# The second attention's plan is reordered; a late tile is transposed and its own columns selected by one matmul

### What does this kernel compute?

```python
x = x + attn_a(layernorm(x))   # 32 heads of 8, rope, causal
x = x + ffn(layernorm(x))      # silu(gate) * up, 256 -> 1024 -> 256
x = x + attn_b(layernorm(x))   # 16 heads of 16, biases, causal
x = x + ffn(layernorm(x))
# attn_b, x is (2, 1024, 256) float32:
Q = (X @ Wq.T + bq).reshape(B, S, H, d) * scale ; K likewise ; V without scale
scores = where(causal, einsum('bqhd,bkhd->bhqk', Q, K), -inf)
out = einsum('bhqk,bkhd->bqhd', softmax(scores), V) ; return out @ Wo.T + bo
```

### Which lines change?

The plan puts the pieces behind the last D in another order. A new piece J projects the keys of tiles 4 and 5 ahead of tiles 6 and 7, and K then projects those of the other two tiles into the same bank, which J holds until then. Three pairs of scores of group 1 stand ahead of the first T instead of one. G and M of groups 1 to 3 move into the middle of the group before, and O moves from the fourth T of the next group to the third. For every tile, the transpose and the selection become one float32 matmul per 128 features, of 160 columns, against the identity and the select matrix side by side.

```diff
--- before.py
+++ after.py
@@ -187,38 +187,36 @@
     beside_down = [("K", 0, 0), ("Q", 0, 0), ("V", 0, 0), ("q", 0, 0)] + spread_keys(0, 0)
     beside_down += [("D", 0, 0), ("K", 0, 1), ("Q", 0, 1), ("V", 0, 1), ("N", 0, 4)] + pairs(0, EARLY_MB)
     beside_down += [("D", 0, 1), ("X", 0, 4), ("q", 0, 1)] + spread_keys(0, 1)
-    beside_down += [("N", 0, 5), ("D", 0, 2), ("V", 0, 2), ("X", 0, 5)] + pairs(1, EARLY_MB) + [("N", 0, 6), ("D", 0, 3), ("X", 0, 6)]
-    rest = [("V", 0, 3)] + pairs(2, EARLY_MB) + [("N", 0, 7), ("X", 0, 7), ("Q", 1, 0), ("K", 1, 0)] + pairs(3, EARLY_MB)[:1]
-    rest += [("q", 1, 0), ("Q", 1, 1)] + pairs(3, EARLY_MB)[1:]
+    beside_down += [("N", 0, 5), ("D", 0, 2), ("V", 0, 2), ("X", 0, 5)] + pairs(1, EARLY_MB) + [("N", 0, 6), ("D", 0, 3)]
+    early = pairs(2, EARLY_MB) + pairs(3, EARLY_MB)
     late = [pairs(g, LATE_MB) for g in range(GROUPS_B)]
-    rest += spread_keys(1, 0)[:2] + late[0][:1] + [("q", 1, 1), ("K", 1, 1)] + late[0][1:2] + spread_keys(1, 0)[2:] + late[0][2:]
-    rest += [("G", 0, 0)] + late[1][:1] + [("M", 0, 0)]
-    last = spread_keys(1, 1)
-    extra = {(0, 0): last[:2], (0, 1): [("V", 0, 4), ("V", 0, 5)], (0, 3): [("V", 0, 6), ("V", 0, 7)], (0, 5): last[2:],
-             (1, 4): [("R", 0, 0)], (1, 6): [("R", 0, 1)]}
+    keys = [spread_keys(1, f) for f in range(HALVES)]
+
+    rest = early[:1] + [("X", 0, 6), ("V", 0, 3), ("J", 1, 0), ("N", 0, 7), ("X", 0, 7), ("J", 1, 1)] + early[1:2]
+    rest += [("Q", 1, 0), ("Q", 1, 1), ("K", 1, 0), ("q", 1, 0)] + early[2:3] + [("K", 1, 1), ("q", 1, 1)] + early[3:]
+    rest += late[0][:1] + keys[0][:1] + late[0][1:2] + keys[0][1:2] + late[1][:1] + keys[0][2:3] + late[1][1:2]
+    rest += late[0][2:3] + keys[0][3:] + late[0][3:] + [("G", 0, 0)] + late[1][2:3] + [("M", 0, 0)]
+    after = {(0, 0): keys[1][:1] + late[1][3:], (0, 1): [("V", 0, 4), ("V", 0, 5), ("G", 0, 1)] + late[2][:1],
+             (0, 2): keys[1][1:2], (0, 3): late[2][1:2] + [("V", 0, 6), ("V", 0, 7)], (0, 4): keys[1][2:3] + [("M", 0, 1)],
+             (0, 5): keys[1][3:] + late[2][2:3], (0, 7): late[2][3:],
+             (1, 0): [("G", 0, 2)], (1, 1): late[3][:1], (1, 2): late[3][1:2], (1, 3): [("M", 0, 2)], (1, 4): late[3][2:3],
+             (1, 6): late[3][3:], (1, 7): [("G", 0, 3)],
+             (2, 1): [("M", 0, 3)], (2, 4): [("R", 0, 0)], (2, 6): [("R", 0, 1)]}
     pieces = 2 * J_PAIRS
     for g in range(GROUPS_B):
-        more = (late[g + 1][1:] if g + 1 < GROUPS_B else [])
         for j in range(pieces):
             rest.append(("T", g, j))
-            rest += extra.get((g, j), [])
             before, j2 = divmod(g * pieces + j - 2, pieces)
             if before >= 0 and j2 % 2 == 0:
                 rest.append(("Z", before, j2 // 2))
             before, j2 = divmod(g * pieces + j - 3, pieces)
+            rest += after.get((g, j), [])
             if before >= 0 and j2 % 2 == 0:
                 rest.append(("W", before, j2 // 2))
-            if more and j % 2 == 0:
-                rest.append(more.pop(0))
-                if not more:
-                    rest.append(("G", 0, g + 1))
             if j == 1 and g > 0:
                 rest.append(("C", 0, g - 1))
-            if j == 3 and g > 0:
+            if j == 2 and g > 0:
                 rest.append(("O", 0, g - 1))
-            if j == 7 and g + 1 < GROUPS_B:
-                rest += late[g + 2][:1] if g + 2 < GROUPS_B else []
-                rest.append(("M", 0, g + 1))
     g = GROUPS_B - 1
     rest += [("Z", g, J_PAIRS - 1), ("W", g, J_PAIRS - 1), ("C", 0, g), ("O", 0, g)]
     return beside_down, rest
@@ -235,15 +233,23 @@
 
 def banks_b():
 
-    banks, before, user = {}, {}, {}
+    banks, before, user, held = {}, {}, {}, []
     at, ring = 0, (0, 1)
     for piece in ORDER_B:
-        if piece[0] in "XKQkqVRSMO":
-            n = 2 if piece[0] == "S" else 1
-            banks[piece] = [ring[(at + i) % len(ring)] for i in range(n)]
-            at += n
+        if piece[0] == "K" and piece[1] == 1:
+            banks[piece], before[piece] = banks["J", 1, piece[2]], []
+            user[banks[piece][0]] = piece
+            held.remove(banks[piece][0])
+        elif piece[0] in "XJKQkqVRSMO":
+            banks[piece] = []
+            while len(banks[piece]) < (2 if piece[0] == "S" else 1):
+                if ring[at % len(ring)] not in held:
+                    banks[piece].append(ring[at % len(ring)])
+                at += 1
+            if piece[0] == "J":
+                held += banks[piece]
             before[piece] = [user.get(b) for b in banks[piece]]
-            user.update({b: piece for b in banks[piece]})
+            user.update({b: ("K", 1, piece[2]) if piece[0] == "J" else piece for b in banks[piece]})
         if piece == FIRST_X[-1]:
             at, ring = 2, tuple(range(6))
         if piece == ("M", 0, 0):
@@ -294,9 +300,10 @@
         ones_rows = sb("ones_rows", [P, 1])
         bias_out = sb("bias_out", [P, DIM])
         rope_sb = sb("rope_sb", [P, TILES, 2 * DA])
-        ident = sb("ident", [P, P])
+        ident_own = sb("ident_own", [P, P + OWN_ROWS])
+        ident = ident_own[:, 0:P]
         ident_b = sb("ident_b", [P, P], BF16)
-        select = sb("select", [P, OWN_ROWS])
+        select = ident_own[:, P:P + OWN_ROWS]
         mask_rows = sb("mask_rows", [P, NT])
         mask_cols_f = sb("mask_cols_f", [P, OWN_ROWS])
         cap = sb("cap", [P, OWN_ROWS])
@@ -640,12 +647,12 @@
 
             def copy_xT_b(t):
                 bank, slot = BANKS_B["X", 0, t][0], t % CHUNK
+                both = PS[:, bank, 0:KC * (P + OWN_ROWS)].rearrange("p (k t) -> p k t", k=KC)
                 act.wait_ge(qb.xt_ready, t + 1)
                 nc.scalar.activation(xnT_b[t // CHUNK][:, :, slot * P:(slot + 1) * P],
-                                     PS[:, bank, 0:DIM].rearrange("p (k t) -> p k t", k=KC),
-                                     ACT.Copy).then_inc(qb.xnT_ready, 1)
+                                     both[:, :, 0:P], ACT.Copy).then_inc(qb.xnT_ready, 1)
                 nc.scalar.activation(xnT_own[:, :, t * OWN_ROWS:(t + 1) * OWN_ROWS],
-                                     PS[:, bank, DIM:DIM + KC * OWN_ROWS].rearrange("p (k t) -> p k t", k=KC),
+                                     both[:, :, P:P + OWN_ROWS],
                                      ACT.Copy).then_inc(qb.own_T_ready, 1)
 
             def part0(q, u, part, heads):
@@ -1279,10 +1286,8 @@
                 bank = BANKS_B["X", 0, t][0]
                 pe.wait_ge(q.xn_ready, t + 1)
                 for k in range(KC):
-                    nc.tensor.transpose(PS[:, bank, k * P:(k + 1) * P], xn[:, t % CHUNK, k * P:(k + 1) * P], ident[:, :])
-                for k in range(KC):
-                    last = nc.tensor.matmul(PS[:, bank, DIM + k * OWN_ROWS:DIM + (k + 1) * OWN_ROWS],
-                                            xn[:, t % CHUNK, k * P:(k + 1) * P], select[:, :], start=True, stop=True)
+                    last = nc.tensor.matmul(PS[:, bank, k * (P + OWN_ROWS):(k + 1) * (P + OWN_ROWS)],
+                                            xn[:, t % CHUNK, k * P:(k + 1) * P], ident_own[:, :], start=True, stop=True)
                 last.then_inc(q.xt_ready, 1)
 
             def transpose_parts(q, u):
@@ -1538,16 +1543,19 @@
                 def project(piece):
 
                     kind, c, f = piece
-                    if kind == "K":
-                        wait(pe, q.xnT_ready, CHUNK * (c + 1))
-                        src, col, n = [xnT_b[c][:, k, :] for k in range(KC)], DIM + f * P, NT
+                    if kind == "Q":
+                        wait(pe, q.own_T_ready, CHUNK * (c + 1))
+                        src, col, cols = [xnT_own[:, k, c * P:(c + 1) * P] for k in range(KC)], f * P, slice(0, P)
                     else:
-                        wait(pe, q.own_T_ready, CHUNK * (c + 1))
-                        src, col, n = [xnT_own[:, k, c * P:(c + 1) * P] for k in range(KC)], f * P, P
+                        tiles = {"J": (0, 2), "K": (2 * c, CHUNK)}[kind]
+                        cols = slice(tiles[0] * P, tiles[1] * P)
+                        wait(pe, q.xnT_ready, CHUNK * c + tiles[1])
+                        src, col = [xnT_b[c][:, k, cols] for k in range(KC)], DIM + f * P
                     for k in range(KC):
-                        last = nc.tensor.matmul(PS[:, BANKS_B[piece][0], 0:n], w_qkv_b[:, k, col:col + P], src[k],
+                        last = nc.tensor.matmul(PS[:, BANKS_B[piece][0], cols], w_qkv_b[:, k, col:col + P], src[k],
                                                 start=(k == 0), stop=(k == KC - 1))
-                    last.then_inc(q.split_in, 1)
+                    if kind != "J":
+                        last.then_inc(q.split_in, 1)
 
                 def picked(kind, i):
                     return pick[:, kind, i, :, :, :].rearrange("p a b d -> p (a b d)")
@@ -1649,13 +1657,13 @@
                 pe.wait_ge(s_in.pick, 1 + 6)
```

(4 more changed lines are left out.)

### What does the profiler show before the change?

The page is one execution under the profiler, slowest core; times in us unless marked ns, Lnnn a source line. Parts: engine busy times, 40 slices in busy tenths (PEclk is TensorE's granted clock), DMA queues, the critical chain, the costliest instruction groups (busy, mean ns, idle before and its releaser), DMA issues.

```text
span 519.7 us, 8697 instructions; the slowest of 8 cores (513.5 to 519.7 us)
## 1 busy us (share of the span) xinstructions
PE 447.2 (86%) x2960; PEld 246.3 (47%) x2984; DVE 347.5 (67%) x1129; ACT 265.2 (51%) x420; POOL 84.0 (16%) x113
## 2 busy tenths in 40 slices
PE   0775769899999999999999999999989796887787
PEld 0441222333333333333332358798868554544487
DVE  2686878999999999999992164643535646765333
ACT  2472415467676767667677753513553134435332
POOL 9400020041412314150403012000000000000000
PEclk9996788999999999999999999989989977978879
DMA  6223100102020201002000000000000000000000
GB/s 185 75 83 119 59 23 0 39 22 60 11 73 2 75 9 56 26 23 59 3 2 3 0 2 1 0 1 0 1 1 1 1 1 0 1 2 1 1 1 21
DMA packets 16603, 13.57 MB, mean 26 GB/s; under 512 B 3888, under 2 KB 15152, under 8 KB 16560
## 3 DMA queue, kind: packets, MB, share of 16 engines
q1 hardware_dynamic: 15248, 12.56, 8.0%
q10 hardware_dynamic: 1312, 0.46, 0.3%
HBM read 10.46 MB, written 2.36 MB: 25 GB/s over the span
## 4 chain that ended last, share of the span: by engine, by line
PE 63%; DVE 17%; issue 8%; ACT 6%; DMA 4%; SPq 0%; ACTq 0%; DVEq 0%
PE PS L1477 16%; PE PS L1384 11%; PE PS L1351 9%; PE PS L1368 8%; DVE mx L982 5%; DVE masked L976 3%; PE PS L1548 2%; DMA w_qkv_a<-in_w_qkv_a 2%; PE PS L1637 2%; PE PS L1392 2%; PE PS L1623 2%; PE PS L1435 1%; PE PS L1593 1%; PE PS L1577 1%; ACT work L714 1%
## 5 line engine op out<-in xcount | busy, mean ns | idle before, releaser
L714 ACT ACTIVATE work<-PS 128x1024 f32<-128x1024 f32 (+1 forms) x192 | 146.9, 811 | 85.0 <-PE PS L1368 83.8
L976 DVE CUSTOM_DVE_ANT_0 masked<-PS,mask_wide 128x128 bf16<-128x128 f32 (+3 forms) x256 | 112.9, 485 | 14.7 <-PE PS L1351 13.1
L1351 PE MATMUL PS<-KT,QT 96*128 96x512 bf16 (+3 forms) x384 | 110.5, 347 | 8.4 <-DVE mx L982 3.5
L1368 PE MATMUL PS<-QT,KT 128*128 128x512 bf16 (+3 forms) x360 | 87.4, 329 | 5.5 <-DMA QT<-mT 2.3
L982 DVE TENSOR_REDUCE mx<-PS 128x1 f32<-128x512 f32 x128 | 83.1, 684 | 8.0 <-PE PS L1351 7.8
L1384 PE MATMUL PS<-work,V 128*32 128x512 f32 (+3 forms) x768 | 82.9, 505 | 0.6 <-POOL work L604 0.3
L604 POOL TENSOR_SCALAR_AFFINE_SELECT work<-work 128x512 f32<-128x512 f32 x64 | 40.9, 638 | 223.2 <-ACT work L714 223.2
L1351 PEld LDWEIGHTS PS<-KT,QT 96*128 96x128 bf16 x384 | 32.1, 99 | 89.9 <-DVE mx L976 39.1
L1368 PEld LDWEIGHTS PS<-QT,KT 128*128 128x128 bf16 x384 | 35.2, 99 | 31.2 <-ACT work L714 7.1
L1075 DVE TENSOR_TENSOR h_sb<-gate_sb,PS 128x512 f32<-128x512 f32 (+1 forms) x24 | 14.3, 598 | 35.4 <-ACT gate_sb L745 35.4
L745 ACT ACTIVATE gate_sb<-PS 128x512 f32<-128x512 f32 (+1 forms) x24 | 12.6, 527 | 48.7 <-PE PS L1477 48.7
(11 more groups left out here) (156 smaller groups left out, 633.0 us busy)
## 6 DMA issues: line engine op xcount, KB each, us to landing
scratch_a<-attn_mem SPq DMA_DIRECT2D x4, 512.0 KB, 3.8
w_piece<-in_w_gate_up SPq DMA_DIRECT2D x8, 256.0 KB, 2.5
QT<-scratch_a SPq DMA_DIRECT2D x16, 96.0 KB
x<-in_x SPq DMA_DIRECT2D x2, 512.0 KB, 9.0
QT<-scratch_a SPq DMA_DIRECT2D x16, 64.0 KB
w_piece<-in_w_down SPq DMA_DIRECT2D x4, 256.0 KB, 2.8
w_qkv_b<-in_w_qkv_b SPq DMA_DIRECT2D x1, 768.0 KB, 7.3
QT<-scratch_a SPq DMA_DIRECT2D x16, 32.0 KB
```

Source lines behind the costliest of these rows:

```text
L714: nc.scalar.activation(PT[:, step % 3, 2 * half:2 * half + 2, off:NT], PS[:, 2 * half:2 * half + 2, off:NT], ACT.Exp, scale=SCALE_A).then_ ...
L976: last = nc.vector.tensor_tensor_reduce(out=masked[:, (len(UNITS) * g + n) % 2, x0 * w:(x0 + 1) * w], in0=PS[:, bank, x0 * w:(x0 + 1) * w] ...
L1351: last = nc.tensor.matmul(dst, QT[0:MAX_ROW, g % 3, i // CHUNK, h, i % CHUNK * P:(i % CHUNK + 1) * P], KT[0:MAX_ROW, g, k0:k0 + w], start= ...
L1368: last = nc.tensor.matmul(PS[:, h, off:NT], KT[:, g, j * P:(j + 1) * P], QT[:, g % 3, c, h, off:NT], start=True, stop=True)
```

### How long did it take before?

| what | value |
|---|---|
| median of 3 runs | 521.52 us (520.89 to 522.63) |
| the profiled execution, its own time | 521.75 us |
| its span, slowest core (2) | 519.7 us |
| spans of the eight cores | 513.5 to 519.7 us |
| busy over the span | PE 86%, DVE 67%, ACT 51%, POOL 16% |
| 420 to 430 us: PE, DVE, ACT busy, clock | 9.62, 6.43, 5.54 us, 0.95 |
| 430 to 440 us | 6.18, 6.14, 4.11 us, 0.73 |
| 440 to 450 us | 10.00, 6.19, 5.04 us, 0.93 |
| 450 to 460 us | 8.21, 5.89, 4.39 us, 0.76 |
| 460 to 470 us | 7.49, 7.30, 3.68 us, 0.84 |
| 470 to 480 us | 7.23, 5.62, 4.56 us, 0.89 |

### What was expected?

No engine is full between the last down tile and the second feed-forward; the order makes TensorE wait for VectorE. 0.55 × 10.0 + 1.5 + 0.5 = 7.5 us, and 521.5 − 7.5 gives 514.0 us, range 509.0 to 519.5.

### Did it help?

The kernel now needs 3.1% less time.

The kernel after took 506.04 us (median of four runs, 503.73 to 510.57) against 522.08 us for the kernel before. The ratio is 0.9693, with a 95% interval of 0.9642 to 0.9745, so it is about 16.0 us faster. The profiled execution took 503.73 us, and its slowest core spans 501.7 us.

What follows compares the result with a forecast made beforehand.

Steps and rivals of the forecast that it cites:

- the clock term: Ahead of the first T, idle stretches slow TensorE's clock; filling half the hole at a slow key projection gains 1.5 us.
- the sum: Gains between last down tile and second feed-forward: 0.55 × 10.0 us of waits, 1.5 us clock, 0.5 us matmul; 7.5 us.
- The waits, taken as half won: TensorE's waits at tile 7, the first maxima transpose and each group's first T: 10.0 us, counted at 0.55.
- The two pairs of reductions: Two more pairs of score reductions stand ahead of the first T, costing some 2.7 us of VectorE.
- The half projections, given the 1.5 us of clock: Key projections of tiles 4 and 5, moved ahead of tiles 6 and 7, fill half the slow-clock hole: 1.5 us.
- The one matmul, forecast at 0.5 us: Fused transpose and selection: 0.60 us a tile instead of 0.75, about 0.5 us on four or five exposed tiles.
- The other side, VectorE falling behind: Score pieces moved forward delay VectorE, banks fill, TensorE waits: 524 us; chance 0.08 of slower by over 0.3%.

### Why the time fell by twice what was forecast

The direction was right, and the waits that were named did shrink; the size was wrong. Forecast were 514.0 us (range 509.0 to 519.5), 7.5 us less than before. Measured were 506.04 us, some 16.0 us less and outside the range. Below, the loop is the second attention from its first transposed scores (T) to its last weighing, the stretch ahead is what lies between its first key projection and the loop, and the tail is all behind the loop. Times of these are means of the eight cores of the profiled execution.

- **The step that failed is the clock term.** The prediction priced the slow clock with 1.5 us, for one slow key projection ahead of the first T, and put it at nothing in the loop and behind it. There it counted the waits alone and took the busy time of TensorE as given. But that busy time was itself inflated: 46.0 us before at a granted clock of 0.75, 37.5 us after at 0.94.
- **The main cause of the measured gain is that the transposes of the maxima of groups 1 to 3 moved from right ahead of each group's first T into the middle of the group before, which takes away TensorE's waits there and the slow clock behind them.** With this placement alone put back, the loop took 51.2 us instead of 42.3 and the kernel 515.45 us instead of 506.04, so it is 9.4 of the 16.0 us. With the placement put back and TensorE computing thrown-away matmuls in the same three places, the loop took 45.7 us and the kernel about 507.9 us. Thus of the loop's 8.9 us the slow clock is 5.5 us, and the waits are the other 3.4 us, with whatever the thrown-away matmuls run over.
- **The clock is not shown to be the larger part of the whole 16.0 us.** With the old order and its waits filled, four cores kept 0.93 through the loop and took 49.4 us, against 53.3 us before and 42.3 us after. And the placement is not enough by itself. With the new loop behind the old order, six of eight cores ran it at 0.84, and the kernel took 516.57 us.
- **The tail was not in the sum.** Behind the last weighing the code did not change, and took 30.2 us after against 32.9 us. With the maxima late again it took 32.5 us, and 31.0 us with those waits filled. The difference starts in the output projection, whose eight matmuls took 3.58 us before and 1.99 us after on core 5 of each. A loop at the high clock did not suffice for that: with the new loop behind the old order, a core that kept its clock through the loop took 3.78 us for the same eight matmuls. What decides it stays open.
- **The waits, taken as half won (5.5 us of 10.0).** Tile 7's wait fell from 3.0 to 0.5 us and the waits for the maxima in the queries from 4.8 to 1.0 us. The first transpose of maxima still waits 2.0 us for VectorE, where it waited 2.2. That is 6.5 us won of 10.0, close to the sum's term. These are the slowest cores of the two; the others differ by 0.4 us at most in these three. Waits of the weighing for the masking, which the sum did not name, were 0.8 to 3.2 us before and 0.9 to 1.1 us after, so on most cores they fell too.
- **The order ahead of the first T.** The stretch fell by 3.5 us though VectorE has 2.5 us more to do there (29.4 to 31.9 us). The two pairs of reductions behind these 2.5 us were forecast at 2.7 us. With the old order ahead of the new loop the stretch took 57.0 us, so order, half projections and fused matmul together are worth 5.5 us there. The half projections alone gave 0.4 us of it directly; without them tile 7 waited 1.4 us. Most of the rest is thus by elimination the place of tile 7 and of the score pairs, which was not run alone.
- **The half projections, given the 1.5 us of clock.** The slow key projection did go, but not through them. Without them, the two key projections of full width took 1.88 and 1.98 us, where the first took 3.62 us before.
- **The one matmul, forecast at 0.5 us.** Alone it gave a ratio of 1.0007, with an interval of 0.998 to 1.0034: no gain that can be measured. The working had 0.60 us for a tile's matmuls, and they take 0.71 us, against 0.75 us before.
- **The other side, VectorE falling behind.** It did not come about in the full change: VectorE is busy 25.8 of 42.3 us in the loop. It did show with the new loop on the old order ahead of it, where the first T waited 3.1 us for its maxima.

The eight-core means of the two profiles differ by 18.6 us, of which 1.3 us lie ahead of the first key projection. Only the matmuls of tiles 0 to 3 changed there. From tile 1's transpose to tile 2's it was 3.42 us before and 3.31 us after on core 5, so about 0.1 us a tile is the change's. The rest of the 1.3 us is not explained, and the same point moves by 1.6 us between the means of the eight kernels that were profiled.

That an idle TensorE loses its clock is what the Trainium skill, "TensorE: Matmul & The Clock Gate", section "What's actually happening", has in the sentence "the default state is throttled, and activity releases the throttle". The runs here agree: with waits of 0.90 and 0.85 us left open the granted clock fell to 0.50, and with the same waits filled it read 0.95 over the loop.
